# Taking the wait on the engine's own last instruction off eight kinds of VectorE and ScalarE instructions

## What was changed

The helper that records an instruction gets a parameter, and eight kinds of instructions are recorded without the wait on their own engine: K's bias, V's bias, Q's bias, the two multiplications of the epilogue, the exp, the GELU and the expert accumulation.

```diff
-    def em(self, e, fn, inc=0):
+    def em(self, e, fn, inc=0, serial=True):
         if e in ("v", "s"):
-            if self.cnt[e] > 0:
+            if serial and self.cnt[e] > 0:
                 self.ops[e].append((("WAIT", e, self.cnt[e]), 0))
             inc = max(inc, 1)
@@ K's bias (VectorE) @@
-                        in0=pb[bank][:], scalar1=bkc[:, c:c + 1], scalar2=None, op0=OP.add), inc=1)
+                        in0=pb[bank][:], scalar1=bkc[:, c:c + 1], scalar2=None, op0=OP.add), inc=1, serial=False)
@@ V's bias, two halves a bank (VectorE) @@
-                            op0=OP.mult, op1=OP.add), inc=1)
+                            op0=OP.mult, op1=OP.add), inc=1, serial=False)
@@ Q's bias (ScalarE) @@
-                        func=AF.Identity, bias=bq8c[:, c:c + 1], scale=0.125), inc=1)
+                        func=AF.Identity, bias=bq8c[:, c:c + 1], scale=0.125), inc=1, serial=False)
@@ the epilogue's multiplications (VectorE) @@
-                            in1=rb_sb[0:64, :], op=OP.mult))
+                            in1=rb_sb[0:64, :], op=OP.mult), serial=False)
-                            in1=rb_sb[64:128, :], op=OP.mult), inc=1)
+                            in1=rb_sb[64:128, :], op=OP.mult), inc=1, serial=False)
@@ the exp (ScalarE) @@
-                                out=pring[slot], in_=pw[tsr][:], func=AF.Exp), inc=1)
+                                out=pring[slot], in_=pw[tsr][:], func=AF.Exp), inc=1, serial=False)
@@ the GELU (ScalarE) @@
-                                bias=b1pp[e % 2][:, hq * 8 + hc:hq * 8 + hc + 1]), inc=1)
+                                bias=b1pp[e % 2][:, hq * 8 + hc:hq * 8 + hc + 1]), inc=1, serial=False)
```

## The program it belongs to

```python
# x: (8, 2048, 1024), one batch element per core
x = x + layernorm(attn(layernorm(x)))        # 16 heads, causal, 2048 tokens
x = x + layernorm(ffn_block(layernorm(x)))
# ffn_block(h):
#   h = h + attn2(layernorm(h) * g1 + b1)    # 16 heads, causal
#   f = layernorm(h) * g2 + b2
#   w = softmax over the top 2 of f @ gate_W, zero elsewhere
#   return h + sum over e of 8 experts:
#              w[:, e] * (gelu(f @ W1[e] + b1[e]) @ W2[e] + b2[e])
# W1[e]: 1024x4096, W2[e]: 4096x1024; every expert computes every token
```

## The kernel as it stood

| what | value |
|---|---|
| time, median of 2 runs | 6584.76 us (6519.74 to 6649.79) |
| time of the profiled execution | 6519.1 us, span 6517.6 us |
| spans of the 8 cores | 6504.4 to 6517.6 us |
| mean granted TensorE clock | 0.923 |
| PE busy | 5625.8 us (86%) |
| VectorE busy | 1543.3 us (24%) |
| ScalarE busy | 1537.7 us (24%) |
| 400 to 1800 us (attentions) | PE busy 1051.41 of 1400 us, ScalarE 490.76 us, clock 0.81 |
| 3200 to 6450 us (experts) | PE busy 3227.36 of 3250 us, clock 1.00 |

### Profiler output for the unedited kernel

How to read it: one execution, slowest core, us unless ns; L and a number is a source line. 1 busy time by engine, 2 the same in 40 slices (tenths; PEclk the granted TensorE clock), 3 DMA queues, 4 the chain that set the end, 5 groups by cost and what they waited for, 6 DMA issues and landing times.

```text
span 6517.6 us, 65952 instructions; the slowest of 8 cores (6504.4 to 6517.6 us)
## 1 busy us (share of the span) xinstructions
PE 5625.8 (86%) x23458; PEld 2246.7 (34%) x23458; DVE 1543.3 (24%) x2528; ACT 1537.7 (24%) x2067; POOL 150.5 (2%) x177
## 2 busy tenths in 40 slices
PE   2777686868888841999999999999999999999996
PEld 1322222222222211344344344344344344344342
DVE  3422313142111045112112122122121121121125
ACT  0034253502444510121121121111112112112111
POOL 0000000000000000000000000000000000000000
PEclk9977788878888865999999999999999999999998
DMA  4100001020001022131231232232222222223213
GB/s 85 23 16 13 26 1 39 7 55 4 13 13 26 1 78 58 27 52 26 30 49 27 30 49 29 29 47 30 37 38 32 43 30 41 34 30 49 30 14 110
DMA packets 195689, 223.72 MB, mean 34 GB/s; under 512 B 6238, under 2 KB 137758, under 8 KB 195370
## 3 DMA queue, kind: packets, MB, share of 16 engines
q0 software_dynamic: 175824, 151.02, 16.5%
q1 hardware_dynamic: 19546, 68.48, 3.1%
HBM read 345.33 MB, written 25.17 MB: 57 GB/s over the span
## 4 chain that ended last, share of the span: by engine, by line
PE 81%; DVE 9%; ACT 4%; issue 3%; DMA 3%; DVEq 0%; ACTq 0%; SPq 0%; POOL 0%; POOLq 0%
PE pw L939 26%; PE pw L970 13%; PE pbO L970 7%; PE pbE L970 7%; PE pbO L615 3%; PE pbE L605 3%; PE pbE L611 3%; PE pw L557 3%; ACT T L584 2%; PE pw L568 2%; PE pw L977 2%; PE pw L650 2%; PE pw L484 2%; PE pw L412 2%; PE pw L444 2%
## 5 line engine op out<-in xcount | busy, mean ns | idle before, releaser
L939 PE MATMUL pw<-T 128*128 128x512 bf16 x8192 | 1775.8, 379 | 3.3 <-DMA T<-L_ffn_exp_W 3.2
L952 ACT ACTIVATE T<-pw,T 128x512 bf16<-128x512 f32 x1024 | 704.5, 688 | 3082.7 <-PE pw L939 3082.6
L939 PEld LDWEIGHTS pw<-T 128*128 128x128 bf16 x8192 | 800.4, 98 | 974.9 <-issue 14.0
L970 PE MATMUL pw<-T 128*128 128x512 bf16 x4096 | 940.9, 380 | 14.7 <-DVE T L987 14.7
L584 ACT ACTIVATE T<-pw 128x1024 bf16<-128x1024 f32 x640 | 655.6, 1024 | 614.1 <-PE pw L557 292.4
L987 DVE SCALAR_TENSOR_TENSOR T<-pbE,T 128x512 f32<-128x512 f32 x256 | 192.1, 750 | 2040.9 <-PE pbE L970 1510.7
L970 PEld LDWEIGHTS pw<-T 128*128 128x128 bf16 x4096 | 390.5, 98 | 569.1 <-issue 119.5
L987 DVE SCALAR_TENSOR_TENSOR T<-pw,T 128x512 f32<-128x512 f32 x512 | 384.3, 751 | 634.6 <-PE pw L970 359.9
L970 PE MATMUL pbE<-T 128*128 128x512 bf16 x2048 | 487.3, 381 | 16.9 <-DVE T L987 16.9
L970 PE MATMUL pbO<-T 128*128 128x512 bf16 x2048 | 487.9, 381 | 0.0
L269 PE MATMUL pw<-T 128*128 128x128 f32 x384 | 93.1, 424 | 429.3 <-DVE T L831 167.5
(11 more groups left out here) (104 smaller groups left out, 2480.4 us busy)
## 6 DMA issues: line engine op xcount, KB each, us to landing
T<-L_ffn_exp_W POOLq DMA_DIRECT2D x32, 2048.0 KB, 21.7
T<-L_ffn_exp_W POOLq DMA_DIRECT2D x128, 512.0 KB, 6.0
T<-xcore SPq DMA_DIRECT2D x32, 512.0 KB, 4.2
T<-x1s SPq DMA_DIRECT2D x32, 512.0 KB, 3.4
x1s<-T SPq DMA_DIRECT2D x16, 512.0 KB, 2.9
atts<-T SPq DMA_DIRECT2D x16, 512.0 KB, 2.6
T<-atts SPq DMA_DIRECT2D x16, 512.0 KB, 4.4
out<-T SPq DMA_DIRECT2D x16, 512.0 KB, 2.6
```

Source lines behind the costliest of these rows:

```text
L939: tk = kb.em("t", lambda E, sub=sub, ts_=ts_, kc=kc, slw=slw, bank=bank: E.matmul(out=pb[bank][:], lhsT=w1r[slw][:, kc * 256 + sub * 128:k ...
L952: tg = kb.em("s", lambda E, hc=hc, ts_=ts_, e=e, hq=hq, bank=bank: E.activation(out=gmv[:, hc * 2048 + ts_ * 512:hc * 2048 + ts_ * 512 + 512],
L970: tk = kb.em("t", lambda E, tt=tt, ds=ds, hc=hc, bank=bank, idx=idx, hq=hq: E.matmul(out=g4[bank], lhsT=gmv[:, hc * 2048 + tt * 128:hc * 2 ...
```

## A guess before measuring

It took TensorE to bound the expert stage, and a chain of waits through exps and epilogues the attentions; terms of 23 to 53 us, taken as 25 us off 6519.7 us, gave 6495 us, range 6455 to 6570 us.

## On the chip

New time over old: 0.9924, so faster.

| | before | changed |
|---|---|---|
| times that are compared, us | 6516.77 to 6526.83 | 6468.46 to 6474.75 |
| ratio | | 0.9924, 95% interval 0.991 to 0.9937 |
| spans of the 8 cores, us | 6504.4 to 6517.6 | 6460.1 to 6469.4 |

Of every kernel in this document, the executions and cores that showed a lower granted clock from start to end are left out. The change made the kernel faster by 0.76%, about 50 us.

A forecast was written before the change was run, and what follows sets the result against it.

The forecast's parts named there:

- Expert stage, GELU: In the expert stage the GELU idled 3082.7 us for TensorE, so whatever it gains is idle time: 0 us.
- Expert stage, accumulation: In the expert stage TensorE ends every wait, so whatever VectorE's accumulation gains is idle time: 0 us.
- Second exp of two: In the attentions, half the exps on the chain, as second of two, gain 0.1 to 0.4 us each: 7 to 27 us.
- Epilogue's multiplications: In the attentions' epilogues, 128 multiplications as 64 pairs gain 0.1 to 0.25 us each: 6 to 16 us.
- Dispatch behind another engine: An instruction behind another engine loses one wait of about 0.05 us, perhaps 200 times on the chain: 10 us.
- The sum: Terms of 23 to 53 us, some falling behind TensorE; 25 us taken off 6519.7 us.
- The way to the other side: In the attentions denser ScalarE sinks the clock from 0.81 to about 0.75, lengthening 1750 us of TensorE work 8%: 6640 us.

## Review

### Why the prediction was right, and which of its terms was short

The prediction was 6495 us, 25 us under the kernel before; the measured times are about 6471 us, 50 us under it. The direction held, but the size was half of what was measured. The range, 6455 to 6570 us, held too, but it would have held for no change as well. **The main cause of the measured gain is the exp.** With only its wait on its own engine taken off, the kernel went from 6521 to 6485 us (ratio 0.9944); with all the others but not the exp, to about 6505 us (0.9965). Two exps in a row took 2.14 us and take 1.94 us, and that shows where TensorE has nothing left but the product that needs them: taking the wait off only in the last block of each pair of heads, 20% of the exps, saved 15.4 of the 18.8 us of TensorE's idle time that all of them saved.

Point by point:

- **Expert stage, GELU: 0 us. Right.** The prediction put nothing on it, as its wait hides behind TensorE. From the first to the last start of the stage's first matrix the mean over 8 cores was 3788.4 us and is 3787.9 us. ScalarE waits for TensorE there, and a faster one waits longer.
- **Expert stage, accumulation: 0 us. Missed.** The prediction put nothing on VectorE's adding of the experts' results either. It is so only while TensorE is the limit. At the end of the kernel VectorE adds the last expert and normalizes tile by tile, and up to the next load each tile took 0.39 us less; that last stretch went from 120.4 to 115.8 us.
- **Second exp of two, 7 to 27 us. Right.** The second of two exps was to gain the gap before it and an overlap with the first. With only the second exp's wait off, TensorE's idle time in the attentions fell by 16.4 us. The overlap, which was put at anything up to an estimated 0.35 us, is 0.10 us, and the gap of 0.09 us goes as well.
- **Epilogue's multiplications, 6 to 16 us. The size is right.** In the epilogue that ends each pair of heads the two multiplications gained 0.13 us, 8 us for 64 epilogues; with all but the exp changed, idle time fell by 8.8 us. But 0.07 of the 0.13 us are the dispatch of the first, and the two do not overlap, which the term allowed for.
- **Dispatch behind another engine, 10 us. Too large.** An instruction that waits for another engine was to start a little sooner with one wait less. With only the first exp of two changed the idle time fell by 3.2 us; the first multiplication of an epilogue, at 0.07 us, adds 4 us, which the 8 us above already hold.
- **The sum, 25 us: this is the step that failed.** As a sum of waits it was nearly exact: TensorE's idle time in the attentions fell by 24.4 us (663.7 to 639.3). That is in part luck, since the terms added to 23 to 53 us and no working led from there to 25. But the time of TensorE's own matmuls was taken as fixed. It fell by 18.1 us (1603.8 to 1585.7) at an equal number of matmuls, as the granted clock rose.
- **The way to the other side: a denser ScalarE lowers the clock from 0.81 to 0.75, 6640 us. Wrong sign.** The mean clock of the attentions went from 0.79 to 0.80.

The clock's share can be seen in one view, the four quarters of the queries in the first attention. The last three columns are clock, DMA share, GB/s. Before, core 5:

```profile
324.46:452.14 127.68, 102.36 (x328) 26.57 (x325) 25.08 (x37) 48.11 (x56) 0.00 (x0) 0.80 0.02 8
516.43:701.37 184.94, 146.18 (x488) 37.97 (x486) 25.08 (x37) 80.89 (x88) 0.00 (x0) 0.82 0.00 1
765.63:982.02 216.39, 180.66 (x648) 48.55 (x645) 25.08 (x37) 113.66 (x120) 0.00 (x0) 0.87 0.00 0
1045.66:1306.03 260.37, 223.93 (x808) 59.96 (x805) 25.13 (x38) 146.43 (x152) 1.64 (x2) 0.88 0.08 13
```

The changed kernel, core 5:

```profile
324.42:444.69 120.27, 95.79 (x328) 25.83 (x326) 25.09 (x37) 46.35 (x56) 0.00 (x0) 0.86 0.02 8
506.93:685.18 178.25, 144.14 (x488) 37.69 (x486) 25.17 (x38) 77.28 (x88) 0.00 (x0) 0.82 0.00 1
749.21:961.73 212.52, 180.32 (x648) 48.56 (x646) 25.12 (x38) 108.33 (x121) 0.00 (x0) 0.87 0.00 1
1025.64:1282.11 256.47, 224.24 (x808) 60.10 (x806) 25.09 (x37) 139.34 (x152) 1.64 (x2) 0.87 0.08 13
```

The quarters have 2, 4, 6 and 8 blocks a pair, that is four times as many exps in the last as in the first, and yet they gained 7.4, 6.7, 3.9 and 3.9 us. The gain does not go with the number of exps; each quarter has eight ends of pairs. In the first quarter 6.6 of 7.4 us are busy time, with the clock up from 0.80 to 0.86. In the last two, busy time hardly moved, and the gain is idle time. Core 5 is the core on which the first quarter's clock gave most. The same quarter on core 0, before and then changed:

```profile
320.92:447.16 126.24, 99.68 (x328) 26.20 (x325) 25.09 (x37) 48.05 (x56) 0.00 (x0) 0.82 0.02 8
319.69:440.33 120.64, 97.50 (x328) 26.16 (x326) 25.09 (x37) 46.33 (x56) 0.00 (x0) 0.84 0.02 8
```

There the busy time fell by 2.2 us; over the six cores with all records, from the quarter's first exp to its end, it fell by 4.6 us in the mean.

What the clock does inside a pair can be read from the chain of waits of the changed kernel, core 5, behind an epilogue:

```profile
1130.54 0.57 PE pbE L605
...
1136.23 0.33 PE pbE L605
```

TensorE has stood idle for most of the epilogue just before. The same product then takes 0.57 us, at the lower of the clock's two levels (1.2 GHz), and 0.33 us some 6 us later, back at the higher (2.4 GHz). The granted clock of a quarter is the mix of the two, so each matmul that changes its level moves the busy time by about 0.24 us.

What stays open is what sets the clock's share. It came with the exp (busy time fell by 20.1 us with the exp alone, by 1.4 us with all but the exp), and with the exp's wait off only in the last block of each pair it fell by 7.9 us. Putting the second exp off by 0.29 us at the end of each pair raised it by 8.9 us on two cores, but on a third it stayed at the level of before, and in single stretches it went against the idle time. That it depends on where the idle times fall, and not only on their sum, is argued from this and not shown. What is shown is that the busy time fell together with the exp's change, in one profiled execution of each kernel.

### What to carry to other kernels

Take an engine's wait on itself off where an instruction stands ready behind its own engine, does not need the result of the one ahead of it (the two exps, multiplications and accumulations here work on different data), and another engine waits for both; look for such places at the ends of a pipelined loop and in the kernel's tail, not in its steady part, where the same wait is hidden. Count the waits that go from the chain, place by place, and not per instruction. Where TensorE's granted clock is below 1 in a stretch, expect that a change of its idle time can change its busy time too (here 18 us of busy time beside 24 us of idle time), of a sign that the idle time alone did not fix, and widen the forecast for it.

### What the runs showed of the hardware

- Without the wait between them, a second exp of 128x1024 started 0.10 us before the recorded end of the first, and a VectorE accumulation 0.09 us before that of the instruction ahead of it. The epilogue's two multiplications, which write different halves of the partitions, did not overlap: 0.03 us still lie between them.
- A satisfied wait of an engine on itself cost 0.05 to 0.07 us in the dispatch behind another engine (0.54 to 0.49 us for the first exp, 0.16 to 0.09 us for the epilogue's first multiplication).
- With 0.2 us taken off each two exps, TensorE's granted clock in the first quarter of the first attention rose from 0.80 to 0.86 on core 5, worth 6.6 us in 128 us, which is more than the idle time saved in any of that core's four quarters (at most 4.7 us); on core 0 it rose from 0.82 to 0.84, worth 2.2 us.
